# A decoder layer on eight cores: the last tile's work reordered, its Silu moved to ScalarE, and six unread products in the first slot

### What is the reference?

```python
x = x + self_attention(layernorm(x))                    # (8, 512, 512)
h = layernorm(x)
scores = (h @ Wq.T + bq) . (ctx @ Wk.T + bk) / sqrt(32) # by head, 512 keys
w = softmax(top_k(scores, 32))
x = x + (w @ selected V) @ Wo.T + bo
h = act_quant(layernorm(x))                             # round(h * 127 / max|h|) by row
g = silu(h @ quant(w_gate).T) * (h @ quant(w_up).T)
x = x + act_quant(g) @ quant(w_down).T
```

### What was edited?

In the last tile the output projection goes to an earlier cell, ahead of the transposes of tile 2. ScalarE writes its normalised rows, and VectorE rounds them. ScalarE's Silu takes the place of Tanh and VectorE's (tanh + 1) * gate, with a first Silu on one column earlier. The last quarter of gate and up, the down product and the store are made in halves of 256 columns. VectorE rounds all four quarters of tile 3 and two of tile 2. Three quarters of tile 2's down product are made ahead of `x2T`, the fourth behind it. The products that keep TensorE busy ahead of the last transposes go from 16 to 10. In the loop, some projections change cells, the last sum of weights goes from slot 5 to 6, and VectorE's list has some steps in other places. In slot 0, three products of the identity with itself go behind each pair of self scores; nothing reads them. Left out below: names, the planning of semaphore counts, and waits.

```diff
--- before.py
+++ after.py
@@ -39,12 +39,13 @@
 EARLY = 2
-WARM = 16
+WARM = 10
 ON_POOL = 3
...
 TAIL = LAG + NS + 1
-DVE_QUARTERS = (1, 3)
+DVE_QUARTERS = {2: (0, 1), 3: (0, 1, 2, 3)}
 
@@ -53,15 +54,15 @@
 
-W_ABS_AT = (-3, -3, 1, 2, 2, 3, 3, 4, 4, 5, 5, 5)
+W_ABS_AT = (-3, -3, 1, 2, 2, 3, 3, 4, 4, 5, 5, 6)
 W_ABS, W_SUM, W_QUANT = -3, 7, 10
...
 
-MLP_QUARTERS = (((16, True), (16, True), (16, False), (17, False)), ((19, True), (19, True), (19, True), (20, True)),
-                ((22, True), (22, True), (22, False), (23, True)), ((26, False), (27, True), (27, True), (27, True)))
+MLP_QUARTERS = (((16, True), (16, False), (16, False), (17, False)), ((19, True), (19, True), (19, True), (20, True)),
+                ((22, True), (22, True), (22, False), (23, True)), ((26, True), (27, True), (27, True), (27, True)))
 MLP_TURN = MLP_DOWN = (18, 21, 24, 27)
...
@@ -176,14 +177,22 @@
     (3, 7, "self_qk", 2, 1), (4, 7, "self_v", 2), (5, 6, "cross_v", 2),
-    (6, 4, "cross_kT", 1), (6, 5, "self_kT", 2), (7, 0, "self_qT", 2),
-    (7, 0, "self_qk", 3, 1), (7, 1, "self_qk", 3, 0), (7, 4, "cross_kT", 2),
-    (7, 6, "cross_v", 1), (8, 0, "cross_v", 0), (8, 3, "cross_kT", 3),
-    (8, 4, "self_v", 3), (8, 6, "cross_v", 3), (9, 7, "self_qT", 3),
+    (6, 4, "cross_kT", 1), (7, 0, "self_qk", 3, 1), (7, 1, "self_kT", 2),
+    (7, 1, "self_qk", 3, 0), (7, 2, "self_qT", 2), (7, 4, "cross_kT", 2),
+    (7, 7, "cross_v", 1), (8, 0, "cross_v", 0), (8, 3, "cross_kT", 3),
+    (8, 4, "self_v", 3), (8, 6, "cross_v", 3), (10, 1, "self_qT", 3),
     (11, 1, "self_kT", 3),
...
 
+TAIL_BANKS = (2, 0, 1, 3, 4, 5, 6, 7)
+DOWN_BEFORE = {NT - 2: 3, NT - 1: NF - 1}
+LAST_QUARTER = (NT - 1, NF - 1)
 
@@ -200,21 +209,30 @@
     if t is not None:
-        u[4 if t == NT - 1 else 5 if t == cross_tile(s) else 1].append(("cross_out", t))
+        u[2 if t == NT - 1 else 5 if t == cross_tile(s) else 1].append(("cross_out", t))
     if x1_tile(s) is not None:
...
         u[0 if x2_tile(s) == NT - 1 else 7].append(("x2T", x2_tile(s)))
-    for early, cell in ((True, 2), (False, 6)):
+    for early, cell in ((True, 2), (False, 7)):
         for t, n in mlp_chunk(s, early):
-            u[cell] += [("gate", t, n), ("up", t, n)]
+            if (t, n) == LAST_QUARTER:
+                u[cell] += [(kind, t, n) for kind in ("gate", "gate_right", "up", "up_right")]
+            else:
+                u[cell] += [("gate", t, n), ("up", t, n)]
     for t in mlp_turn(s):
...
     for t in mlp_down(s):
-        u[7].append(("down", t))
+        if t != NT - 2:
+            u[7].append(("down", t))
+        if t == NT - 1:
+            u[7].append(("down_right", t))
+    for t in mlp_down(s - 1):
+        if t == NT - 2:
+            u[0].append(("down", t))
     for k, f in enumerate(feeds(s)):
...
@@ -643,7 +670,10 @@
                         sp.wait_ge(h_dve, upto("h_dve", ("out", t)))
-                        sp.dma_start(rows(out_rows, t), x2res).then_inc(y_out, step("y_out", t, 16))
+                        if t == NT - 1:
+                            sp.dma_start(rows(out_rows, t)[:, 0:D // 2], x2res[:, 0:D // 2]).then_inc(y_out, step("y_out", t, 16))
+                        else:
+                            sp.dma_start(rows(out_rows, t), x2res).then_inc(y_out, step("y_out", t, 16))
 
...
@@ -885,9 +916,20 @@
                         pe.wait_ge(shared_read, upto("shared_read", (("hT", t, n), 0)))
+                        if t == NT - 1:
+                            for c in range(4 * n, 4 * n + 4):
+                                for right in range(2) if n < NF - 1 else range(1):
+                                    mm = last_product(c, right)
+                            return mm
                         for c in range(4 * n, 4 * n + 4):
...
                         return mm
+                    def last_product(c, right):
+                        ps = shared_ps[C.bank[("down_right" if right else "down", NT - 1)]]
+                        return pe.matmul(ps[:, 0:D // 2], hT[:, c, :], wdT[:, c, right * (D // 2):(right + 1) * (D // 2)],
+                                         start=c == 0, stop=c == KF - 1)
 
@@ -916,6 +958,11 @@
 
+                    def fill(n):
+                        for _ in range(n):
+                            pe.matmul(out_ps[0][:, 0:P], ident[:], ident[:], start=True, stop=True)
                     def unit(u, s, started):
@@ -932,7 +979,7 @@
                         ps = shared_ps[C.bank[u]]
-                        if u != ("down", NT - 1) and kind not in ("self_out", "cross_out"):
+                        if kind not in ("self_out", "cross_out", "down_right") and not (kind == "down" and u[1] in DOWN_BEFORE):
                             freed(pe, u)
@@ -940,8 +987,15 @@
                         elif kind == "x2T":
-                            pe.wait_ge(pool_rows, upto("pool_rows", ("quant", u[1], 0)))
+                            if by_vector(u[1]):
+                                pe.wait_ge(dve_rows, upto("dve_rows", ("quant", u[1])))
+                            else:
+                                pe.wait_ge(pool_rows, upto("pool_rows", ("quant", u[1], 0)))
                             mm = turn(ps, lambda c: rown[:, c * P:(c + 1) * P])
+                        elif u[1:] == LAST_QUARTER and kind != "hT":
+                            at, w = u[2] * 512 + 256 * int(kind in ("gate_right", "up_right")), wuT if kind in ("up", "up_right") else wgT
+                            for c in range(NC):
+                                mm = pe.matmul(ps[:, 0:256], x2T[:, u[1] % 2, c, :], w[:, c, at:at + 256], start=c == 0, stop=c == NC - 1)
                         elif kind in ("gate", "up"):
...
@@ -959,10 +1013,14 @@
                                     freed(pe, ("down", NT - 1))
+                                    freed(pe, ("down_right", NT - 1))
                                 down_part(u[1], u[2] - 1)
                             return
+                        elif kind == "down_right":
+                            for c in range(KF - 4, KF):
+                                mm = last_product(c, 1)
                         elif kind == "down":
-                            for n in range(NF - 1 if u[1] == NT - 1 else 0, NF):
+                            for n in range(DOWN_BEFORE.get(u[1], 0), NF):
                                 mm = down_part(u[1], n)
...
@@ -1002,6 +1060,8 @@
                                     self_scores(s, (j - 1, j))
+                                    if s == 0:
+                                        fill(3 if j == 1 else 3)
                             if n == 0 and turned(s - 1, "cross") is not None:
@@ -1012,6 +1072,10 @@
                                     out_projection(("cross_out", NT - 1), range(2, NC - 1))
+                            if n == CELLS - 1 and s == MLP_DOWN[NT - 2]:
+                                freed(pe, ("down", NT - 2))
+                                for q in range(DOWN_BEFORE[NT - 2]):
+                                    down_part(NT - 2, q)
                             started = halved(s, n)
@@ -1021,6 +1085,12 @@
                         kind = u[0]
+                        if u == ("hT", NT - 2, 0):
+                            act.activation(first_silu[:], minus_half[:, 0:1], ACT.Silu).then_inc(silu_in, 1)
+                        if u == ("x2T", NT - 1):
+                            act.wait_ge(pool_rows, upto("pool_rows", ("ln", NT - 1, 3)))
+                            act.activation(rown[:], x2t, ACT.Identity, bias=mcol[:, 3:4], scale=mcol[:, 1:2]).then_inc(last_norm, 1)
                         act.wait_ge(shared_full, upto("shared_full", u))
@@ -1047,15 +1117,24 @@
                             read(0, x2T[:, u[1] % 2, :, :], four(ps[:]), ACT.Copy, bias=-MAGIC)
+                        elif kind == "gate_right":
+                            read(0, hh[:, u[2], 256:512], ps[:, 0:256], ACT.Silu, scale=gate_scale[:, u[1], 0:1])
                         elif kind == "gate":
+                            if u[2] == 0:
+                                act.wait_ge(pool_rows, upto("pool_rows", ("quant", u[1], 2)))
+                            if by_vector(u[1]):
+                                if u[2] == 0:
+                                    act.wait_ge(silu_in, 1)
+                                act.wait_ge(shared_full, upto("shared_full", ("hT", u[1] - 1, u[2])))
+                                if u[1:] == LAST_QUARTER:
+                                    read(0, hh[:, u[2], 0:256], ps[:, 0:256], ACT.Silu, scale=gate_scale[:, u[1], 0:1])
+                                else:
+                                    read(0, hh[:, u[2], :], ps[:], ACT.Silu, scale=gate_scale[:, u[1], 0:1])
+                                return
                             if (u[1], u[2]) != (0, 0):
...
                                 multiplied(act, "r", *prev)
-                            if u[2] == 0:
```

(109 more changed lines are left out.)

1 line of the change is left out of this document (added).

### What did one profiled run look like?

One profiled execution on the slowest core, in us unless ns is written; L12 is line 12 of the kernel. 1 busy time (PEld: TensorE's weight loads), 2 busy tenths in 40 slices (PEclk: granted clock), 3 DMA queues, 4 the chain that ended last, 5 costly groups with the idle time before them and its releaser, 6 DMA issues.

```text
span 502.2 us, 8644 instructions; the slowest of 8 cores (498.0 to 502.2 us)
## 1 busy us (share of the span) xinstructions
PE 387.4 (77%) x2518; PEld 222.1 (44%) x2518; DVE 434.3 (86%) x949; ACT 318.0 (63%) x794; POOL 241.7 (48%) x314
## 2 busy tenths in 40 slices
PE   0988999899989895778869577687748681397885
PEld 0334544554435473454436355253544440354443
DVE  3715676579999999999999999999999999999671
ACT  1135645565739775999989599876436872278321
POOL 2152415121554427285475726581964963449601
PEclk9997999799998996775998677798859795599998
DMA  6997664713132352325313523200011100001010
GB/s 180 323 342 239 195 234 138 238 30 83 42 101 55 114 190 63 108 85 209 102 70 103 164 90 109 62 1 27 18 51 58 39 22 2 0 29 35 23 42 21
DMA packets 22734, 50.67 MB, mean 101 GB/s; under 512 B 5024, under 2 KB 12704, under 8 KB 18848
## 3 DMA queue, kind: packets, MB, share of 16 engines
q1 hardware_dynamic: 22688, 50.13, 32.2%
HBM read 38.82 MB, written 3.15 MB: 84 GB/s over the span
## 4 chain that ended last, share of the span: by engine, by line
DVE 51%; PE 13%; issue 13%; ACT 8%; POOL 7%; DMA 5%; DVEq 1%; SPq 0%; POOLq 0%; ACTq 0%
DVE wa L1258 18%; DVE top L1251 18%; PE bank L877 4%; DVE woT L1258 3%; DVE snb L1437 3%; DMA stage<-in_mlp 3%; POOL srs L1667 2%; DMA wa<-in_wa 2%; PE bank L854 2%; PE bank L889 2%; DVE wsums L1475 1%; ACT PT L1128 1%; POOL stage L1615 1%; ACT mlp L1215 1%; PE bank L975 1%
## 5 line engine op out<-in xcount | busy, mean ns | idle before, releaser
L1258 DVE MATCH_REPLACE8 wa<-top,wa 128x512 f32<-128x512 f32 x224 | 150.0, 678 | 0.0
L1251 DVE MAX8 top<-wa 128x8 f32<-128x512 f32 x224 | 143.4, 682 | 0.2 <-ACT wa L1142 0.2
L1700 POOL TENSOR_TENSOR wa<-wa 128x512 f32<-128x512 f32 x54 | 67.9, 1277 | 7.9 <-DVE wa L1258 5.0
L1128 ACT ACTIVATE PT<-bank 128x512 f32<-128x512 f32 (+3 forms) x128 | 67.2, 532 | 5.1 <-PE bank L777 4.7
L849 PE MATMUL bank<-ck_stack,cq_stack 128*128 128x512 f32 x64 | 38.6, 604 | 18.4 <-DMA cq_stack<-part 13.9
L877 PE MATMUL bank<-wa,xT 128*128 128x512 f32 x96 | 48.3, 644 | 4.0 <-DVE wa L1468 3.7
L777 PE MATMUL bank<-ident,wa 128*128 128x128 f32 x224 | 42.7, 327 | 9.5 <-ACT PT L1128 9.5
L1157 ACT ACTIVATE wa<-wa,cnb 128x512 f32<-128x512 f32 x56 | 40.8, 746 | 9.6 <-DVE wa L1258 5.5
L1683 POOL TENSOR_SCALAR stage<-stage,winv 128x512 f32<-128x512 f32 x48 | 32.4, 694 | 25.9 <-DMA stage<-in_mlp 25.4
L951 PE MATMUL bank<-mlp,late 128*128 128x512 fp8e4 x128 | 34.6, 424 | 9.6 <-DVE xres L1313 3.0
L777 PEld LDWEIGHTS bank<-ident,wa 128*128 128x128 f32 x224 | 32.9, 169 | 19.6 <-issue 17.9
(11 more groups left out here) (171 smaller groups left out, 792.7 us busy)
## 6 DMA issues: line engine op xcount, KB each, us to landing
stage<-in_mlp SPq DMA_DIRECT2D x24, 1024.0 KB, 6.0
ck_stack<-part SPq DMA_DIRECT2D x64, 64.0 KB, 2.0
wa<-in_wa SPq DMA_DIRECT2D x4, 768.0 KB, 10.7
cq_stack<-part SPq DMA_DIRECT2D x48, 48.0 KB, 1.9
late<-x_rows SPq DMA_DIRECT2D x8, 256.0 KB, 2.9
late<-in_x SPq DMA_DIRECT2D x4, 256.0 KB, 10.5
mlp<-in_ctx_t SPq DMA_DIRECT2D x1, 1024.0 KB, 9.0
mlp<-in_wck SPq DMA_DIRECT2D x1, 1024.0 KB, 12.8
```

Source lines behind the costliest of these rows:

```text
L1128: act.activation(PT[C.turned_into(label)][:, 0:n], turned_ps[C.bank_of(label)][:, 0:n], ACT.Copy, scale=1.0 / REPLACED if which == "cross" ...
L1251: dve.max(top8[:, c % 2, j, r, :], src).then_inc(topk, step("topk", (c, r, "max", j)))
L1258: dve.match_replace(cW(c, j), top8[:, c % 2, j, r, :], src, REPLACED).then_inc(topk, step("topk", (c, r, "replace", j)))
L1700: pool.tensor_tensor(cS(m, j), cS(m, j), cW(m, j), ALU.mult).then_inc(cprob, step("cprob", (m, j)))
```

### How fast was the old version?

| What | Value |
|---|---|
| median of 3 runs | 503.91 us (502.75 to 518.8) |
| profiled execution, its own time | 504.13 us |
| its span (core 2, the slowest) | 502.2 us; the others 498.0 to 501.5 |
| mean granted TensorE clock of core 2 | 0.864 |
| VectorE busy | 434.3 us (86%) |
| TensorE busy | 387.4 us (77%) |
| ScalarE busy | 318.0 us (63%) |
| GpSimd busy | 241.7 us (48%) |
| chain that ended last | VectorE 51%, TensorE 13%, no visible wait 13%, ScalarE 8%, GpSimd 7%, DMA 5% |
| MAX8 and MATCH_REPLACE8 | 224 each, 143.4 and 150.0 us |

### Did it help?

The kernel now needs 1.0% less time.

| | Kernel before | Changed kernel |
|---|---|---|
| median | 503.42 us (4 runs) | 498.37 us (4 runs) |
| ratio | | 0.9898, 95% interval 0.9877 to 0.992 |
| profiled execution, slowest core's span | 502.2 us | 495.6 us |
| first MAX8 of the searches, mean of 8 cores | 104.8 us | 102.7 us |
| start of GpSimd's last product into `oT`, mean of 8 cores | 466.8 us | 465.9 us |

The kernel is 5.05 us faster (503.42 - 498.37), 1.0%. It is 498.5 us before and 492.4 us after, 6.0 less; a core mean has a standard error of 0.2 to 0.4 us. The time itself is that of the slowest core.

The account below looks back on a forecast made before the run. VectorE's top-32 searches (about 110 to 465 us) and a serial tail behind them were taken to bound the kernel. 503.9 less 5.7 for the tail and 1.0 for the earlier searches gave about 497.2 us, range 494.3 to 500.8.

Parts of the forecast that it names:

- The tail saves 5.5 to 6 us: Serial tail behind the searches, to the kernel's end: all tail terms together give 5.5 to 6 us.
- The last projection, moved ahead of two transposes, saves 2.0: Start of the tail: last tile's cross projection goes ahead of tile 2's transposes, moving all behind up about 2.0 us.
- Rounding the last rows on VectorE gives perhaps 0.2: Tail, row block behind the last projection: rounding on VectorE instead of GpSimd gives perhaps 0.2 us.
- Silu takes one of VectorE's three operations per quarter, with the last quarter halved: 1.9 net: Tail, gate and up: VectorE trails by about 0.9 us instead of 3.2; 2.3 saved, less perhaps 0.4 for halved products.
- All rounding on VectorE saves about 1.0: Tail, last maximum to last transposes, 2.2 us before: all four quarters rounded on VectorE save about 1.0 us.
- Output and store in halves give 0.5 to 1: End of the tail: finishing and storing the output in halves gives 0.5 to 1 us.
- The clock-keeping products, ten in place of sixteen, end at about the same time as the transposes' operands come: Tail, ahead of the last transposes: ten products end about when VectorE's rounding is done; no separate gain given.
- The searches start 1 us earlier, and the end follows: Ahead of the searches: moving the last weight sum and two transposes may start them 1 us earlier, counted in full.
- The six unread products give about 0: First slot: six products fall into waits and may shorten the 4.65 us projection behind; about 0 gained.
- VectorE waits at its moved steps, half a microsecond in each slot: Searches, 16 slots: strongest way to end slower, VectorE waiting for operands at moved maxima and rows; about 506 us.

### Why was the prediction right, and which steps missed?

The main cause: the change shortens the serial tail, from GpSimd's last product for the attention to the end, from 33.0 to 26.4 us (mean of eight cores), and nothing else of it is seen in the time. With the changed tail alone the mean span of the cores was 492.6 us, against 492.4 for the whole change and 498.5 for the kernel before. Of the 6.6 us, 5.6 are shorter work and waits; 1.0 is TensorE's clock, which six of the eight cores lost once in the old tail and none loses in the new one. Direction and range were right: 497.2 us was forecast, 494.3 to 500.8, and 498.37 was measured.

- **The tail saves 5.5 to 6 us.** It saves 6.6 on the mean of the cores. On the two cores that kept their clock at 1.00 in the old tail it saves 5.6, as forecast; on the six others 6.8 to 7.0. So the terms were about right together, and the clock was left out.
- **The last projection, moved ahead of two transposes, saves 2.0.** The stage saves 1.94 on the core profiled before and after. But two edits are in it: with the projection back in its old cell and all else changed, the stage takes 2.30 us, against 3.61 before and 1.67 now. The transposes had held the projection up because they waited for GpSimd's rounding of the tile before; with VectorE rounding two of those quarters they are ready at once, and that alone gives 1.3 us. The move adds 0.6. What the move gives with the old rounding was not run; by the rows it would pass the same wait. Right sum; the forecast gave all of it to the move.
- **Rounding the last rows on VectorE gives perhaps 0.2.** The stage from the residual to the first gate product lost 0.67 us. GpSimd's rounding took 0.69 us and VectorE's takes 0.49. About 0.4 came from elsewhere: in the kernel before, a VectorE operation on one column took 0.62 us and ended, at 476.44, with GpSimd's normalisation of 512 columns that ran beside it; now that ScalarE normalises, it takes 0.22 (so on all eight cores of both profiles). The forecast did not have this.
- **Silu takes one of VectorE's three operations per quarter, with the last quarter halved: 1.9 net.** The stage lost 1.67 us (10.28 to 8.61) on the five cores that kept their clock in it, and 2.99 on the three that had lost it. VectorE trails TensorE's gate and up by 1.52 us, where 0.9 was forecast; the 0.4 us set aside for the halved products did not come (7.09 us against 7.07). With Tanh put back in the changed kernel the stage takes 10.79, 2.2 us more.
- **All rounding on VectorE saves about 1.0.** It is 0.93.
- **Output and store in halves give 0.5 to 1.** Where the clock stayed at 1.00 before and after, the last transposes, down products and output took 0.23 us less (6.68 to 6.45), and the end 0.3 less: the lower end of the forecast. How much of this the halves give, and how much the rest of the change, was not tried apart.
- **The clock-keeping products, ten in place of sixteen, end at about the same time as the transposes' operands come.** The gap went from 1.96 to 0.63 us, but no gain was given to it; this is the term that the sum lacked. On three cores of the kernel before, the granted clock fell to 0.64 and 0.52 behind that gap, near the lower of its two levels, 1.2 GHz, and the last stage took 1.2 us more (7.90 us against 6.68). On three others it fell to 0.50 at the start of gate and up, where TensorE had been idle for 1.02 and 0.78 us, and cost 1.3 us there (11.60 us against 10.28). Now it stays at 1.00, which is 2.4 GHz, on all eight. That the gap makes the loss is shown in the changed kernel: with Tanh back the gap was 2.79 us, all eight cores lost the clock, and twelve more unread products, which closed the gap, gave 1.4 us of the tail back. The Trainium skill, "TensorE: Matmul & The Clock Gate", section "What's actually happening", says that the chip sets this clock by how busy TensorE has been of late; these two runs, with a gap of 2.79 us and one of 0.20, agree.
- **The searches start 1 us earlier, and the end follows.** This step failed. They start 2.1 us earlier (mean of the cores), and the end does not follow: all of the change but the tail gave a ratio of 1.0028 (0.9991 to 1.0065). In the profiles, the stretch from the first search to the tail grew by 1.3 us on the mean of the cores, half of it more work of VectorE and half more idle time; on the core profiled before and after, the new waits were 1.5 us, 0.8 of it for a down product. The other 0.9 us were still there at the start of the tail in that pair of profiles (466.8 and 465.9 us), but not in the timed runs. What took them there was not tried apart.
- **The six unread products give about 0.** Nothing else was seen. They shorten the projection behind them from 4.65 to 3.70 us, and without them the first search begins at 102.4 us in place of 102.7.
- **VectorE waits at its moved steps, half a microsecond in each slot.** This was the way to end slower, and it did not come: 1.5 us of new waits in all 16.

So the number was near partly by luck: a tail that saved 1 us more than forecast, by a clock that the forecast left out, met a start that gave 1 us less. The time fell by 5.05 us where the mean span of the cores fell by 6.0 and the tail shrank by 6.6: cores reach the tail up to 5.5 us apart in one run (463.8 to 469.3 us), and the slowest sets the time. Where the 0.6 us between the last two went was not settled; it is little more than the scatter. How much the halves are worth beside Silu was not tried alone.

### What carries over to other kernels?

In a serial tail, count each engine's operations per piece and move one off the engine that trails; then look at what the earlier finish does to TensorE's idle stretch in front of its last work: here its clock was worth 1.4 us beside the 2.2 of the operation. Look at every core before giving a stage its price, because the slowest one may have lost its clock where its neighbours did not. Before crediting a new order, ask what the work ahead was waiting for: making it ready may give most of what passing it gives. An earlier start of a long stretch bound by one engine is not counted until a run shows it at the end.

### What did the runs show of the hardware?

- Idle stretches of TensorE behind dense work at clock 1.00, ahead of the last transposes: behind 1.95 us three cores of one profile had a granted clock of 0.59 to 0.64 and then 0.50, and two stayed at 1.00; behind 1.58 us three cores stayed at 1.00; behind 2.79 us all eight lost it (on one core 0.69 and then 0.50; three still had 1.00 for the first 1.5 us); behind 0.63 and 0.20 us all stayed at 1.00.
- A clock lost in gate and up, at 32 passes of 512 columns, made them take 8.75 us in place of 7.07.
- A VectorE operation on one column took 0.62 us beside a GpSimd operation of 512 columns, with which it ended, and 0.22 us without it, on all eight cores of each profile.
- Gate and up products of 256 columns for the last quarter cost TensorE almost nothing extra: sixteen passes took 1.91 us, and gate and up together 7.09 us against 7.07.
- ScalarE's table load for Silu took 1.28 us and the first Silu ran 1.30 us after its start (469.23, 470.53). ScalarE then still waited 0.67 us for TensorE, so the load did not lengthen the tail. The Trainium skill, "ScalarE activation tables: per-element evaluation and per-set limits", section "What a function is on this engine", gives 1283 ns for the one table load between functions of different sets; the 1.28 us of this trace agree.
